# Second layer norm by rows and transposing DMAs, first w2t slice ahead of the stores, feed-forward scales behind the row product

## The chip, the cores and the metric

The kernel runs on one core of a Trainium2 chip. The metric is the device time of one execution in microseconds (us), the median of several runs. The engines are called PE (TensorE, matmuls), DVE (VectorE), ACT (ScalarE), POOL (GpSimd) and SP (SyncE, which here issues every DMA).

## The reference

An adaptive-layer-norm transformer block over x of 4 batches x 2048 tokens x 512 channels, all float32. Cut to what matters:

```
sa, ca, ga, sb, cb, gb = rows of (silu(c) @ wmod)            # one set for each batch
h = layernorm(x) * (1 + ca) + sa
x = x + ga * attention(h)          # linear attention by cumulative sums, group norm, Wo
h = layernorm(x) * (1 + cb) + sb
x = x + gb * ( fwht(silu(h W1^T) * (h W3^T)) W2^T )          # hidden width 2048
```

## The kernel before, in words

Each float32 product is made of three fp16 products: both factors are split into a high and a low fp16 half, and high x high, high x low and low x high are summed in a PSUM bank. That is why matmuls come in threes (L1912, L1914, L1916 for the hidden products, L1988, L1990, L1991 for the products with W2).

**Attention part (`phase1`, to about 760 us).** The 8192 tokens are 16 tiles of 512. Five calls follow each other: b = 0 with `prep="max"` (batch 0; peaks of the weights are found beside it), b = 1 and 2 with `prep="w13"` (W1 and W3 are scaled, combined and stored to DRAM beside it), b = 3 with `prep="w2"` (W2 is transformed beside it, slices of w2t come through `stage_a` and are multiplied on PE by `mixing_slice`, L1740), and b = 4 with `prep="none"` (the last output products). From tile 4 on the layer-normed rows are split into fp16 halves by rows and turned by one DMA per tile that transposes from SBUF to SBUF (L472, 1 MB); PE waits for it by `h1_in`. The tile's 3 x 4 row products (v, k, r) go by L1694 to L1696. `block_maxima` and `ffn_scales` on DVE, with an all-reduce over partitions on POOL between them (L721), give the scales of the feed-forward part; they are computed in the last tile of b = 0. When batch 0 is done, DVE aggregates its group-norm statistics (L1551) and PE sums them over partitions (L1768).

**Feed-forward part (from about 760 us).** Eight stages (`st`, `NS = 8`) of 1024 tokens. The hidden product and the product with W2 are done by a seven-product scheme for 2 x 2 blocks (Strassen's, in Winograd's form): the operand of the tokens consists of B11, B21, B22 and the sums T1 to T4 (`hop`, 7 x 4 x 512 fp16 on 128 partitions, 28 KB of each partition), that of the weights of A11 to S4. A stage has two halves (`hb = 2 * st + half`). A half is eight hidden steps (`hidden_step`, `it` 0 to 7, each 7 products of 6 matmuls, 128x512) and then `down`: seven products of 48 matmuls, 128x256, with the slices of W2, in the order A11, A12, S1, S2, S3, A22, S4; the first three come in an early part (3/4, `range(PAIRS - 1)`) and a late part, and `fourth` and `third` of the last hidden step (6 matmuls each, 128x512) lie between the early parts. The operand of the next stage is prepared during this one: SP loads two tiles of x1 into `xh`, DVE does their layer norm (`layer_norm2`), PE transposes them with 128x128 float32 transposes (L1702; `ln2_transposes`: four groups of four in hidden steps 1 to 4 of the second half, four more groups in its `down`), ACT scales and shifts them out of PSUM into `h_sum` (`modulate2`, L832), POOL makes the sums T1 to T4 (`combine_h`), and ACT and DVE write the high and low halves into `hop` (`high_h`, `low_h`, L1438).

**The queue of SP.** Every DMA is issued by SP in program order, each behind its wait. Weights of the hidden steps come one step at a time into three buffers (`load_w13`, L533; the load for step m + 3 waits for `p3_ready`, the end of `third` of step m). Slices of W2 come into four buffers (`load_w2`, L557): the slice of product i = 4 (the fifth) of a `down` waits for `q1_ready`, the end of the first product's late part, and so on. In the second half of a stage the last `load_w13` waits for `third` inside `down`, and the next entry is that slice.

Of the kernel before, what the change touches and what calls it, by code (L numbers as in the profile page):

```python
# [21 lines left out]
ALU = mybir.AluOpType  # L22
# [29 lines left out]
B11, B21, B22, T1, T2, T3, T4 = range(7)  # L52
W2_ORDER = (B11, B21, T1, T2, T3, T4, B22)
# [8 lines left out]
def adaln_block_kernel(nc, x, w_att, w13, w2t, c_t, w_mod, columns, identity, hadamard, mixing, out):  # L62
    with ExitStack() as ctx:
# [47 lines left out]
        xh = [place(49 + 8 * i, [P, TC, D]) for i in range(2)]  # L111
# [86 lines left out]
        def ln2_source(st, kk, j):  # L198

            return (xp if st == 0 else xh)[j % 2], kk + 2 * (j // 2)  # L200
# [40 lines left out]
        x1_dram = nc.dram_tensor("x1_scratch", [NT, P, TC * D], F32).ap()  # L241
        gate_b_dram = nc.dram_tensor("gate_b_scratch", [NB, 2, 2, TC, 64], F32).ap()
# [18 lines left out]
        watt_in = [sem(f"watt_in{i}") for i in range(4)]  # L261
        wmod_in = [sem(f"wmod_in{i}") for i in range(6)]
# [24 lines left out]
        h1_hi = sem("h1_hi")  # L287
        h1_done = sem("h1_done")
        h1_in = sem("h1_in")
        rows_done = sem("rows_done")  # L290
# [88 lines left out]
        def _(sp):  # L379
# [60 lines left out]
            def phase1(b, wo, prep, last=False):  # L440
                for t in range(TPB):
# [11 lines left out]
                    if prep == "w2":  # L453

                        sp.wait_ge(prep_lo, 2 * 3 * TPB)
                        waits(sp, had_ready, 4 * t)
                        sp.dma_start(stage_a.rearrange("p (a b) -> p a b", a=HC), w2_cols[t]).then_inc(prep2_in, 16)
# [5 lines left out]
                    elif prep != "none" and not (last and t == TPB - 1):  # L463

                        sp.wait_ge(h1_done, KC * (n + 2))
                        if not (last and t >= TPB - 2):
                            sp.dma_start(xa, x_tiles[n + 2]).then_inc(xa_in, 16)
                        else:
                            sp.sem_inc(passed, 1)
                        sp.wait_ge(r_ready, KC * n)  # L470
                        sp.sem_inc(passed, 1)
                        sp.dma_start_transpose(h1t[(t + 1) % 2].rearrange("p l i (k t) -> p (l i k) t", t=P),  # L472
                                               h_rows.rearrange("p l i d -> p (l i d)")).then_inc(h1_in, 16)
                    if prep != "none" and not last and t == 2:
                        sp.wait_ge(ln_done, TC * (n + 2))
                        sp.sem_inc(passed, 1)
# [39 lines left out]
                    if wo:  # L516
# [3 lines left out]
                                     ).then_inc(x1_out[t % 2], 16)  # L520
                        sp.wait_ge(x1_out[t % 2], 32 * (b - 1) + 16 * (t // 2 + 1))
                        if prep != "none" or t < 2:
                            sp.dma_start(xr[t % 2], x_tiles[n - 2]).then_inc(xr_in[t % 2], 16)
                    if prep == "w13":

                        sp.wait_ge(prep_lo, 2 * (n + 1))
                        sp.dma_start(w13_dram[4 * t:4 * t + 4, :, b - 1].rearrange("m p w -> p m w"),
                                     stage_h.rearrange("p (m w) -> p m w", m=4)).then_inc(prep_out, 16)
# [15 lines left out]
            with sp.Fori(1, 3) as b:  # L544
# [17 lines left out]

# [1537 lines left out]
```

## Time and profile before

| | us |
|---|---|
| median of 3 runs (2538.76 to 2539.88) | 2538.99 |
| the profiled execution's own time | 2539.5 |
| its span, first to last instruction | 2537.7 |
| PE busy | 2500.9 (99% of the span) |
| DVE busy | 1821.1 (72%) |
| ACT busy | 1091.9 (43%) |
| POOL busy | 971.1 (38%) |
| mean granted TensorE clock | 0.997 of full speed |
| chain that ended last: PE | 93% of the span |

The busy table says how long each engine had an instruction under way. The chain of waits follows the work back from the last instruction; where it names PE, PE was waiting for nobody. A matmul's duration in the trace (379 ns, 128x512) is longer than the distance from one start to the next (216 ns), since matmuls overlap; the distance is what one costs. A number in square brackets behind a timeline row is idle time of the engine before it and who ended it.

### The profile page before, as it was taken

Reading aid. Unit: us, or ns where it says so; the run is one execution under the profiler, and the core shown is the slowest. Engines: PE = TensorE matmul, PEld = TensorE weight load, DVE = VectorE, ACT = ScalarE, POOL = GpSimd, SP = SyncE. Lnnn points to the kernel's source line nnn. Section 1 sums busy time; section 2 is a strip of 40 time slices with the busy share of each in tenths; the row PEclk is TensorE's granted clock in tenths of the full one; section 3 lists DMA queues with packets and bytes.
Section 4 is the critical chain, followed back from the end, with each engine's and each line's share of the span. In section 5 each row is a group of like instructions: output and inputs, shape, how many; then the busy total and the mean of one; then the engine's idle time right before and its main releaser. Section 6 shows DMA issues by size and latency. Waiting matters only on the chain.

```text
span 2537.7 us, 37364 instructions
## 1 busy us (share of the span) xinstructions
PE 2500.9 (99%) x14384; PEld 1405.6 (55%) x14384; DVE 1821.1 (72%) x2254; ACT 1091.9 (43%) x1570; POOL 971.1 (38%) x692
## 2 busy tenths in 40 slices
PE   7999999999999999999999999999999999999999
PEld 2444444444444756657475665747566574756656
DVE  7888889978776676768567676756767675675655
ACT  3225535444465353444425344442534444253433
POOL 0113435346564344235234423523442352344323
PEclk9999999999999999999999999999999999999999
DMA  7353564646556325323532532353253235324321
GB/s 255 130 171 111 151 208 138 211 151 195 178 191 255 102 102 187 121 84 111 201 102 102 188 120 84 112 200 102 102 188 119 84 112 199 102 102 156 118 85 72
DMA packets 154520, 361.93 MB, mean 143 GB/s; under 512 B 56936, under 2 KB 72680, under 8 KB 146800
## 3 DMA queue, kind: packets, MB, share of 16 engines
q1 hardware_dynamic: 154352, 359.67, 41.8%
q8 instruction: 108, 1.77, 0.3%
q14 instruction: 60, 0.49, 0.1%
HBM read 287.26 MB, written 59.80 MB: 137 GB/s over the span
## 4 chain that ended last, share of the span: by engine, by line
PE 93%; POOL 3%; DMA 2%; issue 1%; DVE 1%; ACT 0%; SPq 0%; POOLq 0%; ACTq 0%; DVEq 0%
PE bank L1912 15%; PE bank L1914 15%; PE bank L1916 15%; PE bank L1991 8%; PE bank L1990 8%; PE bank L1988 8%; PE bank L1694 6%; PE bank L1696 6%; PE bank L1695 6%; PE bank L1871 1%; PE bank L1873 1%; PE bank L1872 1%; PE bank L1702 1%; POOL arena L739 1%; PE bank L1740 1%
## 5 line engine op out<-in xcount | busy, mean ns | idle before, releaser
L1912 PE MATMUL bank<-arena 128*128 128x512 f16 x1792 | 679.8, 379 | 0.7 <-ACT arena L799 0.7
L1914 PE MATMUL bank<-arena 128*128 128x512 f16 x1792 | 679.8, 379 | 0.0
L1916 PE MATMUL bank<-arena 128*128 128x512 f16 x1792 | 679.8, 379 | 0.0
L799 ACT ACTIVATE arena<-bank 128x512 f32<-128x512 f32 (+1 forms) x502 | 297.0, 596 | 861.2 <-PE bank L1916 696.7
L1988 PE MATMUL bank<-arena 128*128 128x256 f16 x1792 | 488.7, 273 | 0.0
L1991 PE MATMUL bank<-arena 128*128 128x256 f16 x1792 | 488.7, 273 | 0.0
L1990 PE MATMUL bank<-arena 128*128 128x256 f16 x1792 | 488.7, 273 | 0.0
L799 ACT ACTIVATE arena<-arena 128x512 f16<-128x512 f32 (+3 forms) x440 | 386.9, 923 | 126.6 <-POOL arena L770 39.8
L765 POOL TENSOR_TENSOR arena<-arena 128x512 f32<-128x512 f32 x64 | 95.1, 1485 | 608.8 <-DVE arena L1597 409.6
L1694 PE MATMUL bank<-arena 128*128 128x512 f16 x768 | 292.9, 381 | 7.2 <-DVE arena L1197 4.8
L1695 PE MATMUL bank<-arena 128*128 128x512 f16 x768 | 292.9, 381 | 0.0
L1696 PE MATMUL bank<-arena 128*128 128x512 f16 x768 | 292.8, 381 | 0.0
L1916 PEld LDWEIGHTS bank<-arena 128*128 128x128 f16 x1792 | 175.0, 98 | 211.7
L1912 PEld LDWEIGHTS bank<-arena 128*128 128x128 f16 x1792 | 175.0, 98 | 204.9 <-ACT arena L799 1.2
L1914 PEld LDWEIGHTS bank<-arena 128*128 128x128 f16 x1792 | 175.1, 98 | 203.5
L792 POOL TENSOR_TENSOR arena<-arena 128x512 f32<-128x512 f32 x128 | 160.8, 1269 | 133.0 <-DVE arena L1652 133.0
L1631 DVE TENSOR_TENSOR arena<-arena,bank 128x512 f32<-128x512 f32 x128 | 87.9, 687 | 151.7 <-PE bank L1916 151.7
L714 POOL TENSOR_TENSOR arena<-arena 128x512 f32<-128x512 f32 x64 | 88.1, 1382 | 278.4 <-DVE arena L1478 117.9
L1990 PEld LDWEIGHTS bank<-arena 128*128 128x128 f16 x1792 | 175.1, 98 | 25.8
L1988 PEld LDWEIGHTS bank<-arena 128*128 128x128 f16 x1792 | 175.0, 98 | 25.4
L1991 PEld LDWEIGHTS bank<-arena 128*128 128x128 f16 x1792 | 175.0, 98 | 20.6
L768 POOL TENSOR_TENSOR arena<-arena 128x512 f32<-128x512 f32 x64 | 87.5, 1367 | 253.2 <-DVE arena L1644 253.2
(170 smaller groups left out, 3554.4 us busy)
## 6 DMA issues: line engine op xcount, KB each, us to landing
arena<-w_scratch SPq DMA_DIRECT2D x128, 896.0 KB, 4.6
arena<-w_scratch SPq DMA_DIRECT2D x112, 512.0 KB, 3.5
arena<-x SPq DMA_DIRECT2D x32, 1024.0 KB, 5.9
arena<-x_scratch SPq DMA_DIRECT2D x30, 1024.0 KB, 6.9
x_scratch<-arena SPq DMA_DIRECT2D x16, 1024.0 KB, 3.9
w_scratch<-arena SPq DMA_DIRECT2D x8, 1792.0 KB, 8.8
arena<-w SPq DMA_DIRECT2D x8, 1024.0 KB, 4.9
arena<-w2t SPq DMA_DIRECT2D x8, 1024.0 KB, 7.7
```

Source lines behind the costliest of these rows:

```text
L765: nc.gpsimd.tensor_tensor(s3, x, y, ALU.subtract).then_inc(s_done, 1)
L792: nc.gpsimd.tensor_tensor(channels(x1[u], tp, h), channels(x1[u], tp, h), two_chunks(act1[tp]), ALU.add).then_inc(y_done, 1)
L799: return nc.scalar.activation(dst, src, ACT.Copy, scale=scale)
L1694: nc.tensor.matmul(psum, a_hi, b_hi, start=(i == 0), stop=False)
L1695: nc.tensor.matmul(psum, a_hi, b_lo, start=False, stop=False)
L1696: last = nc.tensor.matmul(psum, a_lo, b_hi, start=False, stop=(i == len(pairs) - 1))
L1912: nc.tensor.matmul(psum[:, :], buf[:, kk, 2 * w, :], hop[:, h, 2 * kk, :], start=(first and kk == 0), stop=False, skip_group_check=True)
L1914: nc.tensor.matmul(psum[:, :], buf[:, kk, 2 * w, :], hop[:, h, 2 * kk + 1, :], start=False, stop=False, skip_group_check=True)
L1916: end = nc.tensor.matmul(psum[:, :], buf[:, kk, 2 * w + 1, :], hop[:, h, 2 * kk, :], start=False, stop=(last and kk == 1), skip_group_chec ...
L1988: nc.tensor.matmul(out_half, hi, w[:, :, q, 0, :], start=(first and q == 0 and tc == 0), stop=False, skip_group_check=True)
L1990: nc.tensor.matmul(out_half, hi, w[:, :, q, 1, :], start=False, stop=False, skip_group_check=True)
L1991: end = nc.tensor.matmul(out_half, lo, w[:, :, q, 0, :], start=False, stop=(last and q == PAIRS - 1), skip_group_check=True)
```

## The change

1. **Second layer norm by rows (stages 1 to 7; stage 0 stays as it was).** The next stage's tokens come in four chunks of 2 x 128 rows (`load_chunk`, two buffers `xc`). DVE computes the statistics and applies `(x - mean) * (1 + cb)` and `* rstd + sb` with rows of `ab2` (broadcast from `rows2_scratch`); POOL makes the sums (`chunk_sums`), ACT and DVE write high and low fp16 halves into `rows2`; SP stores each chunk to `h_scratch` in DRAM (`store_chunk`, 896 KB). When the last chunk has landed, seven DMAs that transpose (`turn`, 512 x 512 fp16 each) bring B11, B21, T2, T1, T3, T4, B22 into `hop`. The groups of PE transposes, `modulate2`, `combine_h`, `high_h` and `low_h` of these stages are gone. PE waits at the next stage's first products for `hop_in` of each operand.
2. **w2t ahead of stores.** The first slice of w2t is loaded at the end of b = 2, ahead of the store of w13; and the load of `xr` now comes behind that store in all tiles of b = 1 and 2.
3. **Feed-forward scales behind the row product.** The last block maximum, `block_maxima` and the POOL all-reduce move from c = 1 to c = 2 of the last tile of b = 0; `ffn_scales` moves from c = 3 to behind `modulate_rows` of that tile, and is followed by two DVE operations that scale the rows of sb and 1 + cb. In b = 0 the load of x comes behind the transposing DMA. ACT waits in b = 1 for the rows' store before it writes `stage_h`.
4. SP's loop over b = 1, 2 is unrolled.

```diff
@@ SP, phase1
-                        if not (last and t >= TPB - 2):
+                        if not (last and t >= TPB - 2) and prep != "max":
                             sp.dma_start(xa, x_tiles[n + 2]).then_inc(xa_in, 16)
                         sp.wait_ge(r_ready, KC * n)
                         sp.dma_start_transpose(h1t[(t + 1) % 2]..., h_rows...).then_inc(h1_in, 16)
+                        if prep == "max":
+                            sp.dma_start(xa, x_tiles[n + 2]).then_inc(xa_in, 16)
+                    if prep == "w13" and b == 1 and t == 0:
+                        sp.wait_ge(rows_done, 3)
+                        sp.dma_start(rows2_dram, mod_rows[0:NB, SB * D:(CB + 1) * D]).then_inc(rows_out, 16)
...
+                    if prep == "w13":
+                        sp.wait_ge(prep_lo, 2 * (n + 1))
+                        if b == 2 and t == TPB - 1:
+                            sp.dma_start(stage_a.rearrange("p (a b) -> p a b", a=HC), w2_cols[0]).then_inc(prep2_in, 16)
+                        sp.dma_start(w13_dram[...], stage_h...).then_inc(prep_out, 16)
+                    if wo:
                         sp.wait_ge(x1_out[t % 2], 32 * (b - 1) + 16 * (t // 2 + 1))
                         if prep != "none" or t < 2:
                             sp.dma_start(xr[t % 2], x_tiles[n - 2]).then_inc(xr_in[t % 2], 16)
@@ SP, feed-forward part
+            def store_chunk(st, i):
+                g = TC * (st - 1) + i
+                sp.wait_ge(chunk_lo[g % 2], 3 * (g // 2 + 1))
+                if i == 0 and st > 1:
+                    for j in range(7):
+                        sp.wait_ge(hop_in[j], 16 * st)
+                sp.dma_start(h_dram[P * i:P * (i + 1)], rows2[g % 2].rearrange("p j k w -> p (j k w)")
+                             ).then_inc(chunk_out[g % 2], 16)
+            def turn(st, j):
+                if j == B11:
+                    for i in range(2):
+                        sp.wait_ge(chunk_out[i], 32 * st + 16)
+                sp.wait_ge(operand_used[j], HC * st)
+                at = T * STAGED.index(j)
+                sp.dma_start_transpose(hop[:, j], h_dram[:, at:at + T]).then_inc(hop_in[j], 16)
...
                     for m in range(HALF):
                         if HALF * hb + m + 3 < NS * HC:
                             load_w13(HALF * hb + m + 3)
+                        if half == 0 and m == 0 and more:
+                            load_chunk(st + 1, 0)
+                            load_chunk(st + 1, 1)
+                        if half == 0 and m == HALF - 1 and more:
+                            store_chunk(st + 1, 0)
+                            load_chunk(st + 1, 2)
+                        if half == 1 and m == 4 and more:
+                            store_chunk(st + 1, 2)
+                        if half == 1 and m == HALF - 1 and more:
+                            store_chunk(st + 1, 3)
...
-                    for r in range(7 * hb + 4, min(7 * hb + 11, 14 * NS)):
+                    if half == 1 and more:
+                        for j in (B11, B21, T2, T1, T3):
+                            turn(st + 1, j)
+                    for i, r in enumerate(range(7 * hb + 4, min(7 * hb + 11, 14 * NS))):
                         load_w2(r)
+                        if half == 1 and more and i < 2:
+                            turn(st + 1, (T4, B22)[i])
+                        if half == 0 and more and i == 5:
+                            store_chunk(st + 1, 1)
+                            load_chunk(st + 1, 3)
@@ DVE
-                            if prep == "max" and t == TPB - 1 and c == 1:
+                            if prep == "max" and t == TPB - 1 and c == 2:
                                 block_maxima()
...
-                            if prep == "max" and t == TPB - 1 and c == KC - 1:
-                                ffn_scales()
...
+                        if prep == "max" and t == TPB - 1:
+                            ffn_scales()
+                            for v in (SB, CB):
+                                row = mod_rows[0:NB, v * D:(v + 1) * D]
+                                nc.vector.tensor_scalar(row, row, float(v == CB), scale[0:NB, S_H2:S_H2 + 1], ALU.add, ALU.mult
+                                                        ).then_inc(rows_done, 1)
@@ DVE, feed-forward part: where the four chunks stand
+                if half == 0 and it == 1:
+                    chunk_statistics2(st, 0)
+                if half == 0 and it == 3:
+                    chunk_normalise(st, 0)
+                if half == 0 and it == 5:
+                    chunk_low_blocks(st, 0)
+                if half == 0 and it == 7:
+                    chunk_low_sums(st, 0)
...
+                if half == 1 and it == 6:
+                    chunk_low_sums(st, 3)
@@ PE
-                if hb % 2 == 1 and hb < 2 * NS - 1 and it >= 1 and it <= KC:
-                    ...
-                    ln2_transposes(st, 0, j, 5 + j % 2)
...
+                if turned:
+                    pe.wait_ge(hop_in[B11], 8 * hb + 16)
...
-                if more:
-                    for j in (2, 3):
-                        pe.wait_ge(h2_read, 2 * KC * (st + 1) + KC + j - 1)
-                        ln2_transposes(st + 1, 1, j, 1 + 2 * (j % 2))
```

The queue of SP at the end of a stage's second half, before: the loads of w13 (each waits for `p3_ready`), and then the slices of W2, each behind the product that frees its buffer.

```order
L533 DMA arena<-w13_scratch 128x3584 [waits p3_ready] x8
L557 DMA arena<-w2_scratch 128x2048 [waits q1_ready]
L557 DMA arena<-w2_scratch 128x2048 [waits q2_ready]
L557 DMA arena<-w2_scratch 128x2048 [waits q5_ready]
L557 DMA arena<-w2_scratch 128x2048 [waits q6_ready]
```

The same place in the changed kernel (three of the eight loads of w13 stand behind the store of chunk 2):

```order
L546 DMA arena<-w13_scratch 128x3584 [waits p3_ready] x3
L599 DMA h_scratch<-arena 128x3584 [waits chunk_lo1]
L611 DMA_TRANSPOSE arena<-h_scratch 128x4x512 [waits p1_ready,chunk_out1,chunk_out0]
L611 DMA_TRANSPOSE arena<-h_scratch 128x4x512 [waits p2_ready]
L611 DMA_TRANSPOSE arena<-h_scratch 128x4x512 [waits p6_ready]
L611 DMA_TRANSPOSE arena<-h_scratch 128x4x512 [waits p7_ready] x2
L570 DMA arena<-w2_scratch 128x2048 [waits q1_ready]
L611 DMA_TRANSPOSE arena<-h_scratch 128x4x512 [waits p4_ready]
L570 DMA arena<-w2_scratch 128x2048 [waits q2_ready]
L611 DMA_TRANSPOSE arena<-h_scratch 128x4x512 [waits p3_ready]
L570 DMA arena<-w2_scratch 128x2048 [waits q5_ready]
```

One store and five transposing DMAs now stand between the last load of w13 and the first slice of W2, and the first of the five waits until both chunk stores have landed.

POOL in the last tile of b = 0, before and then in the changed kernel; the two `ISA` rows without a wait stand ahead of the all-reduce and ahead of the next multiplication.

```order
L714 TENSOR_TENSOR arena<-arena 128x512 [waits n_done,state_done,r_read] x2
L721 ISA
L721 ISA arena<-arena 128x4 [waits block_peak]
L714 ISA
L714 TENSOR_TENSOR arena<-arena 128x512 [waits n_done,state_done,r_read] x2
```

```order
L780 TENSOR_TENSOR arena<-arena 128x512 [waits n_done,state_done,r_read] x3
L787 ISA
L787 ISA arena<-arena 128x4 [waits block_peak]
L780 ISA
L780 TENSOR_TENSOR arena<-arena 128x512 [waits n_done,state_done,r_read]
```

The all-reduce has moved from between the tile's second and third multiplication to between its third and fourth.

## Rows read from the trace of the kernel before

**Rows 1.** The page, busy us and share of the span.
```profile
PE 2500.9 (99%) x14384; PEld 1405.6 (55%) x14384; DVE 1821.1 (72%) x2254; ACT 1091.9 (43%) x1570; POOL 971.1 (38%) x692
```

**Rows 2.** Waits of PE: engine, line, releaser, us in total, times, longest us.
```profile
PE bank L1740 <- DMA arena<-w2t: 4.0, 1, 4.0
```

**Rows 3.** Windows, one stage: us, busy of PE, PEld, DVE, ACT, POOL, clock, DMA share, GB/s.
```profile
1014.00:1235.00 221.00, 221.00 (x1373) 134.49 (x1372) 149.98 (x178) 95.71 (x144) 83.29 (x58) 1.00 0.38 131
```

**Rows 4.** The same window, instructions of L1702 alone (PE, PEld).
```profile
1014.00:1235.00 221.00, 4.47 (x32) 3.81 (x32) 1.00 0.38 131
```

**Rows 5.** Timeline of PE, second half of stage 0: start, us, engine, line, op.
```profile
879.30 0.60 PE L1702 MATMUL bank<-arena 128*128 128x128 f32 x4
879.74 0.38 PE L1912 MATMUL bank<-arena 128*128 128x512 f16 x1
...
951.07 1.04 PE L1702 MATMUL bank<-arena 128*128 128x128 f32 x8
951.94 0.27 PE L1988 MATMUL bank<-arena 128*128 128x256 f16 x1
```

**Rows 6.** Timeline of PE, first matmul of the second `down` of stage 1.
```profile
1162.52 0.27 PE L1988 MATMUL bank<-arena 128*128 128x256 f16 x1
```

**Rows 7.** Timeline of SP's queue around it; a merged row ends with its last issue.
```profile
1134.22 35.34 SPq L533 DMA_DIRECT2D arena<-w_scratch  x5
1179.27 24.77 SPq L557 DMA_DIRECT2D arena<-w_scratch  x7
```

**Rows 8.** DMA issues: count, KB each, median us from issue to landing.
```profile
arena<-w_scratch SPq DMA_DIRECT2D x128, 896.0 KB, 4.6
arena<-w_scratch SPq DMA_DIRECT2D x112, 512.0 KB, 3.5
```

**Rows 9.** Timeline of SP's queue, transposing DMAs of 1 MB: behind a load of x, and alone.
```profile
597.80 7.57 SPq L472 DMA_TRANSPOSE arena<-arena  x1
...
642.79 4.88 SPq L472 DMA_TRANSPOSE arena<-arena  x1
```

**Rows 10.** Windows: first and fourth us of that last transpose; plain loads and stores.
```profile
643.00:644.00 1.00, 1.00 (x6) 0.49 (x5) 0.91 (x2) 0.73 (x2) 0.38 (x1) 1.00 0.02 8
646.00:647.00 1.00, 1.00 (x6) 0.49 (x5) 1.00 (x2) 0.69 (x1) 0.65 (x1) 1.00 1.16 218
537.00:538.00 1.00, 1.00 (x6) 0.43 (x5) 0.31 (x1) 0.00 (x0) 0.69 (x2) 1.00 1.04 426
```

**Rows 11.** Chain of waits: start, us, the first two mixing slices of w2t.
```profile
544.61 5.37 PE bank L1740 x8
...
593.14 3.43 PE bank L1740 x8
```

**Rows 12.** Windows, behind the wait for w2t and behind the waits at tile 4.
```profile
545.00:550.00 5.00, 5.00 (x9) 1.93 (x8) 2.00 (x3) 2.06 (x3) 0.00 (x0) 0.66 1.22 291
193.00:200.00 7.00, 7.00 (x35) 3.13 (x33) 6.06 (x11) 0.78 (x1) 0.00 (x0) 1.00 0.01 2
```

**Rows 13.** Timeline of PE, tile 4: its first matmul, and the sums over partitions.
```profile
182.47 0.39 PE L1694 MATMUL bank<-arena 128*128 128x512 f16 x1 [2.41 <-DMA arena<-arena]
192.44 0.35 PE L1768 MATMUL bank<-arena 128*128 128x1 f32 x2 [2.04 <-DVE arena L1551]
```

**Rows 14.** Timeline of POOL, last tile of batch 0.
```profile
173.92 1.20 POOL L721 PARTITION_ALL_REDUCE arena<-arena  x1 [6.08 <-issue]
182.61 2.49 POOL L714 TENSOR_TENSOR arena<-arena 128x512 f32<-128x512 f32 x2 [7.50 <-issue]
```

**Rows 15.** Timeline of DVE: first and last of the 17 operations of `ffn_scales`; L1551.
```profile
184.51 0.13 DVE L1333 COPY arena<-arena 128x1 f32<-128x1 f32 x1
187.69 0.16 DVE L1346 TENSOR_TENSOR arena<-arena 128x1 f32<-128x1 f32 x1
191.71 0.59 DVE L1551 BATCH_NORM_AGGREGATE arena<-arena 128x2 f32<-128x96 f32 x1 [0.15 <-DVE arena L1363]
```

**Rows 16.** Groups of one stage, 1014 to 1236: count, busy us, mean ns, idle before.
```profile
L1438 DVE TENSOR_TENSOR arena<-arena 128x2048 f16<-128x2048 f32 x2 | 6.0, 2991 | 4.4 <-ACT arena L799 4.4
```

More of the change, by code:

```diff
@@ L543, in _ @@
             phase1(0, False, "max")
-            with sp.Fori(1, 3) as b:
+            for b in range(1, 3):
                 phase1(b, True, "w13")
@@ L789, in _ @@
                     for j, (u, h) in enumerate(((0, 0), (1, 1), (1, 0), (0, 1))):
+                        if more and half == 0 and j == 1:
+                            chunk_power(st + 1, 2)
+                            chunk_sums(st + 1, 1)
                         for tp in range(2):
@@ L1052, in high_hidden @@
                 if it == HALF + 1:
-                    if next_st:
-                        for j in range(2):
-                            modulate2(next_st, 1, j, 1 + 2 * (j % 2))
                     sums(q, pair)
@@ L1113, in _ @@
                         hidden_step(hb, it)
+                        if more:
+                            chunk_turn(st + 1, half, it)
+                    if half == 0 and more:
+                        chunk_high_blocks(st + 1, 1)
                     for tp in range(2):
@@ L1116, in _ @@
                         copy(up0[tp], chain_b[tp][:, :]).then_inc(q1_copied, 1)
-                    if half == 1 and more:
-                        for j in range(2, KC):
-                            modulate2(st + 1, 1, j, 1 + 2 * (j % 2))
-                    if half == 1 and more:
-                        high_h_blocks(st + 1, 1)
                     for tp in range(2):
@@ L1124, in _ @@
                         copy(up1[tp], chain_b[tp][:, :]).then_inc(v2_copied, 1)
-                    if half == 1 and more:
-                        high_h_sums(st + 1, 1)
                     for tp in range(2):
@@ L1129, in _ @@
                         copy(u3_b[tp], chain_b[tp][:, :]).then_inc(v3_copied, 1)
+                    if half == 0 and more:
+                        chunk_high_sums(st + 1, 1)
         @block.vector
@@ L1669, in _ @@
                         gate_rows(hb, 0, tp, up0[tp], 0)
-                    if half == 1 and more:
-                        low_h(st + 1, 1)
+                    if half == 0 and more:
+                        chunk_low_blocks(st + 1, 1)
+                        chunk_statistics2(st + 1, 2)
                     for tp in range(2):
@@ L1677, in _ @@
                         gate_rows(hb, 1, tp, u3_b[tp], 1)
+                    if half == 0 and more:
+                        chunk_low_sums(st + 1, 1)
+                        chunk_normalise(st + 1, 2)
                     for tp in range(2):
```

233 lines of the change are left out of this document (167 added, 66 removed).

## The prediction

> **What bounds the kernel now.** I read the busy table first: PE is busy for 2500.9 us of a span of 2537.7 [rows 1]. The list of PE's waits comes next. In the feed-forward part it has almost nothing; in the attention part the wait for the first slice of w2t stands out, 4.0 us [rows 2]. In the windows of a whole stage PE is busy in every microsecond at full clock, while DVE is busy for 150 of 221 us [rows 3]. So there only two things count: matmuls that leave PE's own queue, and new waits of PE. Work that moves to DVE, ACT, POOL or the DMA costs nothing as long as PE finds its operand ready. The profiled execution took 2539.5 us, 0.5 above the median; the sum is made against it.
>
> **The transposes that go.** A group of four float32 transposes starts at 879.30 and the next product at 879.74: 0.44 us. Eight of them in `down` take 951.94 - 951.07 = 0.87 [rows 5]. A stage has 32 [rows 4], four groups in the hidden steps and twice two in `down`: 4 x 0.44 + 2 x 0.87 = 3.5 us. Seven stages have them: **-24.5 us**. It all lies on the path, because PE is the path.
>
> **What takes their place: seven turns in the queue of SP.** All of it is counted from T, the start of the second `down` of a stage, 1162.52 in stage 1 [rows 6].
> - The last load of w13 is issued at the end of the merged row, 1134.22 + 35.34 = 1169.56, less its 0.33 issue: T + 6.7. It waits for `third`, in `down`, and stays in front of everything new.
> - The store of chunk 3 is issued behind it at about T + 7.1. The load ahead lands 4.6 us after its issue [rows 8], T + 11.3; the store has as many bytes (0.92 MB) and needs 2.1 us more at the 426 GB/s of a busy window [rows 10]: landed at T + 13.4. The first turn waits for that.
> - Five turns of 512 KB follow, each t us, 1.2 us after the first issue (a transpose issued at 642.79 moves next to nothing before 644 [rows 9, 10]).
> - Only then comes the slice of W2 for the fifth product. Now it is issued at 1179.27, T + 16.7 [rows 7]. It is 512 KB and lands in 3.5 us alone [rows 8], some 2.1 us after the bytes ahead of it: T + 13.4 + 1.2 + 5t + 2.1 = T + 16.7 + 5t.
> - PE needs it, without transposes, after 192 matmuls of 0.109 and 12 of 0.216 us (four products, `fourth` and `third`): T + 23.5.
>
> PE stalls for **5t - 6.8 us in each of seven stages**. The sixth and seventh slices have one turn each ahead of them and 5.2 us of product to cover it, and the turns themselves land well before the next stage, at T + 39: no further stall.
>
> The price t is not in the trace, since no DMA transposes from DRAM there. The nearest row is the transpose from SBUF to SBUF: 1 MB alone holds SP for 4.88 us, and 7.57 behind a load of x [rows 9], moving 218 GB/s [rows 10]; half of that is t = 2.44, or 3.8 crowded. The other end is a plain transfer at 426 GB/s: t = 1.25, no stall. Twice 218 is 436, just about the plain peak: from SBUF to SBUF each byte crosses SBUF's side twice, from DRAM once, so the row speaks for less than 2.44, but does not show that the crossing is the limit and not the turning. I take the middle, t = 1.85: 2.4 us a stage, **+16.8 us**.
>
> The Trainium skill, "DMA: Bandwidth & Descriptors", section "Latency and other measured facts", gives a DMA transpose an effective 261 GB/s. By that estimate t is 2.0, the stall 3.2, and this term +22.4 instead of +16.8.
>
> **The clock.** Behind the wait of 4.0 us for w2t the granted clock of the next five microseconds is 0.66, a mixture of the two levels; behind the wait of 2.0 at tile 4 it stays 1.00 [rows 12, 13]. A stall of 2.4 I count without it, one of over 4 with another 1.9.
>
> **w2t ahead of the stores.** The wait of 4.0 goes [rows 2]: the load no longer queues behind 1.8 MB of w13 and 1 MB of xr. The mixing slice behind it takes 5.37 us, the next one 3.43 [rows 11]; at full clock the first should too: -1.9. Together **-6.0**. Late next is nothing: the load of xr that is pushed back is used two tiles later, about 80 us.
>
> **Scales behind the row product.** Before, tile 4 has two waits, 2.41 and 2.04 [rows 13]. The first goes: the block maximum of c = 1 leaves the path of `low_rows`, and the transpose no longer follows a load of x (7.57 against 4.88 [rows 9]). But POOL's all-reduce sits between idle times of 6.08 and 7.50 us that nothing else explains [rows 14], and it now stands behind c = 2 of the tile instead of c = 1. I work out (estimates): multiplication of c = 2 done at 174.4, as its inputs from DVE and ACT allow, all-reduce at 180.5, the last multiplication at 189.2 instead of 183.9, bn_stats and L1551 (now ending at 192.3 [rows 15]) at 191.9. PE reaches the sums about 2.4 us earlier, at 187.6, and waits 4.5. Then `ffn_scales` (184.51 to 187.85 [rows 15]) and two small operations stand behind `modulate_rows`, ahead of tile 4's first k x v: 2.3 us more wait. 6.8 against 4.45: **+2.4**, bounds -4.5 (POOL's idle is only what the profile can't see) and +5.
>
> **DVE, ACT, POOL.** Of DVE, the layer norm and `low_h` go (L1438 alone 6.0 us a stage for half of its work [rows 16]) and twice as many scale operations on rows and the same subtractions come: some 9 us more a stage, 159 of 218. They are spread over the hidden steps, where each step of 9.1 us has little of DVE idle. I allow 0.3 us a stage, **+2**; from 0 to 1.5 a stage. ACT loses eight `modulate2`, POOL keeps the same sums: nothing.
>
> **The sum.** -24.5 + 16.8 - 6.0 + 2.4 + 2 = -9.3: 2539.5 - 9.3 = 2530.2 for the profiled execution, 2529.7 for the median.
>
> **The rivals.**
> 1. *The turns run as fast as plain loads.* t up to 1.5, no stall or 0.7. For it: the factor of two above. Against: no row of a transpose over 218 GB/s. 2529.7 - 16.8 = 2513, with the small terms at their best 2508. The Trainium skill, "Advanced Engine Details and Errata", section "X-Bar Transpose (TRN2)", says "TRN2 transpose DMAs are as fast as regular DMAs"; by that rule this rival is the outcome.
> 2. *The slice of W2 is late behind the turns: slower.* Mechanism: five turns at the SBUF rate, t = 2.44, hold the fifth product's slice back until T + 28.9; the stall is 5.4 us, the clock falls behind it, 1.9: 7.3 x 7 = 51. -24.5 + 51 - 6.0 + 2.4 + 2 = +25: 2564. At t = 3.8 it is 12.2 + 1.9 a stage, +73: 2612. It decides from a stall of 3.7 us a stage (26.1 / 7), t = 2.1. For it: the only transposes in the trace. Against: their double crossing.
> 3. *The change doesn't free PE*: DVE's crowded steps make PE wait in the hidden steps for `c22_done` or the copies behind it, 1.5 us a stage, with the turns as forecast: +8.5, 2538. Against: DVE still waits for PE and ACT in each step.
>
> **How the numbers follow.** Forecast (t 1.5 to 2.1) 0.33, rival 1 0.25, rival 2 0.35 (0.1 of it beyond t = 2.6), rival 3 0.07. A measurement of this kernel can tell 0.2%, 5.1 us, from no change. Faster: rival 1 and nearly all of the forecast, 0.54; the same: the forecast's upper edge and rival 3, 0.09; slower 0.37. The range runs from rival 1, 2508, to rival 2 with t a little above 2.44, 2568. The faster cases' own range is 2508 to 2534.
>
> **What would show it.** The list of PE's waits should have one entry of the W2 products for the load of w2_scratch, seven times, about 2.4 us each: that is the step that decides. The issues of the turns in SP's queue give t directly, the distance of the second `down`'s start to the first turn should be 13.4. The stages should be 218.4 us plus the stall. No L1702 in stages 1 to 7; no wait of L1740's line; waits of about 4.5 and 2 us at tile 4, with a granted clock under 1 behind them. The forecast is wrong if the turns land in under 1.4 or over 2.1 us each, if the chunk store lands elsewhere than at T + 13.4, or if PE waits in the hidden steps.

## The result, and the profile after

The changed kernel takes 2710.93 us (median of 4 runs, 2705.39 to 2713.21), the kernel before 2538.88 us (4 runs, 2538.02 to 2539.88). The ratio is 1.067, 95% interval 1.066 to 1.0686: 172 us slower. The forecast was 2529.7 us with a range of 2508 to 2568, so direction and range were both missed. The profiled execution took 2712.5 us, with a span of 2710.7.

First the busy table of the changed kernel and the head of its chain of waits, the lines that answer to [rows 1]:

```profile
PE 2534.2 (93%) x14160; PEld 1401.3 (52%) x14160; DVE 1853.7 (68%) x2382; ACT 1058.8 (39%) x1570; POOL 991.5 (37%) x762
...
PE 78%; DMA 6%; DVE 5%; POOL 4%; SPq 3%; ACT 2%; issue 2%; POOLq 0%; ACTq 0%; DVEq 0%
```

There are 224 matmuls fewer, the 7 x 32 transposes, and still PE is busy for 33 us more. A matmul's busy time grows when the clock falls, so this table already says that two things were lost: waits (99% busy became 93%) and clock. The list of PE's waits (engine, line, releaser, us in total, times, longest) names the first:

```profile
PE bank L2188 <- DMA arena<-w_scratch: 58.1, 7, 9.2
PE bank L2188 <- ACT arena L891: 35.4, 7, 5.1
PE bank L2105 <- DVE arena L1814: 34.2, 7, 7.6
PE bank L2105 <- ACT arena L891: 16.1, 7, 2.3
...
PE bank L1961 <- DVE arena L1734: 5.6, 1, 5.6
```

Four new waits, each in seven stages, 143.8 us together. Only the first was in the prediction, at 16.8. Line L2188 is the first matmul of a W2 product (L1988 of before), L2105 the first of a hidden product (L1912 of before). The wait for w2t [rows 2] is gone. Windows of the changed kernel, one stage, the five microseconds behind each of the four waits, and one stretch without a wait (columns as in [rows 3]):

```profile
985.00:1232.00 247.00, 226.47 (x1344) 134.03 (x1344) 155.38 (x196) 90.94 (x144) 85.95 (x68) 0.96 0.47 147
1029.00:1034.00 5.00, 5.00 (x16) 1.85 (x15) 3.26 (x6) 2.73 (x5) 0.71 (x1) 0.67 0.31 63
1034.00:1039.00 5.00, 5.00 (x25) 2.29 (x24) 3.66 (x5) 4.25 (x7) 3.10 (x3) 1.00 0.31 124
1102.00:1107.00 5.00, 5.00 (x24) 3.59 (x25) 4.93 (x6) 0.43 (x1) 2.75 (x2) 0.50 0.01 3
1179.00:1184.00 5.00, 5.00 (x17) 1.96 (x16) 2.48 (x4) 2.49 (x4) 0.00 (x0) 0.66 0.88 316
1232.00:1237.00 5.00, 4.71 (x23) 3.28 (x24) 0.00 (x0) 0.00 (x0) 0.00 (x0) 0.50 1.13 273
```

A stage lasts 246 to 247 us instead of 222. The first row is the stage, the third is the stretch without a wait. Behind every wait the clock is at 0.50 to 0.67 (0.50 is the lower of its two levels, 1.2 of 2.4 GHz), and 1.00 again soon after. Counted from 1.00, the four windows lose 5 x (0.33 + 0.50 + 0.34 + 0.50) = 8.4 us a stage, 58 us in seven.

What PE waits for is read from the timelines around each wait, stage 1. The four ends of waiting, on PE:

```profile
1028.85 0.57 PE L2105 MATMUL bank<-arena 128*128 128x512 f16 x1 [4.47 <-DVE arena L1814]
...
1101.99 0.40 PE L2188 MATMUL bank<-arena 128*128 128x256 f16 x1 [5.06 <-ACT arena L891]
...
1178.57 0.39 PE L2105 MATMUL bank<-arena 128*128 128x512 f16 x1 [2.30 <-ACT arena L891]
...
1232.29 0.37 PE L2188 MATMUL bank<-arena 128*128 128x256 f16 x1 [8.88 <-DMA arena<-w_scratch]
```

Behind the first stands DVE, which itself stood at the statistics of the new chunk:

```profile
1024.82 1.42 DVE L1552 BATCH_NORM_STATS2 arena<-arena 128x6 f32<-128x512 f32 x2 [6.56 <-DMA arena<-x_scratch]
...
1028.12 0.68 DVE L1814 TENSOR_TENSOR arena<-arena,bank 128x512 f32<-128x512 f32 x1
```

Behind the second and the third stands ACT, first at rows that DVE has not normalised, then at a sum of POOL that stands behind POOL's four new chunk sums (L852 to L858, 1169.87 to 1173.31, 3.4 us):

```profile
1100.52 0.94 ACT L891 ACTIVATE arena<-arena 128x512 f16<-128x512 f32 x2 [5.93 <-DVE arena L1571]
1101.36 1.07 ACT L891 ACTIVATE arena<-bank 128x512 f32<-128x512 f32 x2
...
1176.39 1.06 ACT L891 ACTIVATE arena<-arena 128x1024 f16<-128x1024 f32 x1 [4.21 <-POOL arena L836]
```

Behind the fourth is SP's queue: the reloads of x1 (L621) and the chunk loads (L589) at the head of the stage, which also explain the first wait, and the turns (L611) at its end:

```profile
1012.91 0.81 SPq L621 DMA_DIRECT2D arena<-x_scratch  x2
1016.64 0.32 SPq L546 DMA_DIRECT2D arena<-w_scratch  x1
1017.01 0.96 SPq L589 DMA_DIRECT2D arena<-x_scratch  x2
...
1206.77 0.43 SPq L599 DMA_DIRECT2D h_scratch<-arena  x1
1214.95 12.48 SPq L611 DMA_TRANSPOSE arena<-h_scratch  x5
1227.48 0.58 SPq L570 DMA_DIRECT2D arena<-w_scratch  x1
```

The second `down` of this stage starts at T = 1199.69. The store of the last chunk is issued at T + 7.1, as worked out, the first turn at T + 15.3 (not 13.4), five turns take 12.48 us (2.5 each, not 1.85; in stages 0 and 2 to 4 they take 11.4 to 12.2), the slice of W2 is issued at T + 27.8, and PE goes on at T + 32.6. It had been ready at 1232.29 - 8.88 = T + 23.7 (23.5 in the prediction). The merged row of the five turns, one by one:

```profile
1214.95 3.03 SPq L611 DMA_TRANSPOSE arena<-h_scratch  x1
1218.03 2.44 SPq L611 DMA_TRANSPOSE arena<-h_scratch  x1
1220.52 2.16 SPq L611 DMA_TRANSPOSE arena<-h_scratch  x1
1222.73 2.42 SPq L611 DMA_TRANSPOSE arena<-h_scratch  x1
1225.19 2.24 SPq L611 DMA_TRANSPOSE arena<-h_scratch  x1
```

### The profile page after: what moved, and what is told of

Read it like the earlier page. It is cut to its first block, busy times and chain, and to the rows that moved or that the text cites. A ratio compares the mean times of both kernels' runs of the same rounds, so it can differ in the third digit from the quotient of the medians.

```text
span 2710.7 us, 37011 instructions
## 1 busy us (share of the span) xinstructions
PE 2534.2 (93%) x14160; PEld 1401.3 (52%) x14160; DVE 1853.7 (68%) x2382; ACT 1058.8 (39%) x1570; POOL 991.5 (37%) x762
## 4 chain that ended last, share of the span: by engine, by line
PE 78%; DMA 6%; DVE 5%; POOL 4%; SPq 3%; ACT 2%; issue 2%; POOLq 0%; ACTq 0%; DVEq 0%
PE bank L2105 13%; PE bank L2109 13%; PE bank L2107 13%; PE bank L1887 6%; PE bank L1889 6%; PE bank L1888 6%; PE bank L2188 5%; PE bank L2190 5%; PE bank L2191 5%; SPq L611 3%; DMA h_scratch<-arena 2%; DMA arena<-x_scratch 2%; PE bank L2064 2%; PE bank L2065 2%; PE bank L2066 2%
## 5 line engine op out<-in xcount | busy, mean ns | idle before, releaser
L2105 PE MATMUL bank<-arena 128*128 128x512 f16 x1792 | 688.6, 384 | 50.3 <-DVE arena L1814 34.2
L891 ACT ACTIVATE arena<-bank 128x512 f32<-128x512 f32 (+1 forms) x502 | 296.6, 595 | 933.1 <-PE bank L2109 651.3
L2188 PE MATMUL bank<-arena 128*128 128x256 f16 x1792 | 503.9, 281 | 93.5 <-DMA arena<-w_scratch 58.1
L2190 PE MATMUL bank<-arena 128*128 128x256 f16 x1792 | 503.7, 281 | 0.0
L2191 PE MATMUL bank<-arena 128*128 128x256 f16 x1792 | 502.8, 281 | 0.0
L891 ACT ACTIVATE arena<-arena 128x512 f16<-128x512 f32 (+5 forms) x496 | 398.4, 841 | 204.0 <-POOL arena L836 77.3
L831 POOL TENSOR_TENSOR arena<-arena 128x512 f32<-128x512 f32 x64 | 97.1, 1517 | 619.8 <-DVE arena L1786 449.6
L2105 PEld LDWEIGHTS bank<-arena 128*128 128x128 f16 x1792 | 176.9, 99 | 269.6 <-DVE arena L1814 37.6
L884 POOL TENSOR_TENSOR arena<-arena 128x512 f32<-128x512 f32 x128 | 171.1, 1339 | 325.9 <-DVE arena L1839 325.8
L2109 PEld LDWEIGHTS bank<-arena 128*128 128x128 f16 x1792 | 177.2, 99 | 217.2 <-issue 10.7
L2107 PEld LDWEIGHTS bank<-arena 128*128 128x128 f16 x1792 | 177.2, 99 | 208.8 <-issue 7.4
L2188 PEld LDWEIGHTS bank<-arena 128*128 128x128 f16 x1792 | 180.6, 101 | 127.7 <-issue 59.8
L2190 PEld LDWEIGHTS bank<-arena 128*128 128x128 f16 x1792 | 180.5, 101 | 30.4
L2191 PEld LDWEIGHTS bank<-arena 128*128 128x128 f16 x1792 | 180.9, 101 | 25.9
L780 POOL TENSOR_TENSOR arena<-arena 128x512 f32<-128x512 f32 x64 | 88.2, 1384 | 279.0 <-DVE arena L1663 112.9
L1824 DVE SCALAR_TENSOR_TENSOR arena<-arena 128x512 f32<-128x512 f32 x128 | 147.6, 1153 | 22.7 <-ACT arena L1172 22.7
```

The costliest lines, as they stand in the source:

```text
L884: nc.gpsimd.tensor_tensor(channels(x1[u], tp, h), channels(x1[u], tp, h), two_chunks(act1[tp]), ALU.add).then_inc(y_done, 1)
L891: return nc.scalar.activation(dst, src, ACT.Copy, scale=scale)
L1824: nc.vector.scalar_tensor_tensor(out=x, in0=x, scalar=un_up, in1=act0, op0=ALU.mult, op1=ALU.mult).then_inc(hid0_done, 1)
L2105: nc.tensor.matmul(psum[:, :], buf[:, kk, 2 * w, :], hop[:, h, 2 * kk, :], start=(first and kk == 0), stop=False, skip_group_check=True)
L2107: nc.tensor.matmul(psum[:, :], buf[:, kk, 2 * w, :], hop[:, h, 2 * kk + 1, :], start=False, stop=False, skip_group_check=True)
L2109: end = nc.tensor.matmul(psum[:, :], buf[:, kk, 2 * w + 1, :], hop[:, h, 2 * kk, :], start=False, stop=(last and kk == 1), skip_group_chec ...
```

## The experiments

Twelve kernels were run. Four take one cause each out of the changed kernel, one is another way for the same cause, two put two parts of the change alone into the kernel before, two combine, one looks for the rest, and two measure the turns. "Before" was 2538.4 to 2538.9 us beside all of them.

**e1: the slice of W2 behind one turn.**

```
-                        for j in (B11, B21, T2, T1, T3):
-                            turn(st + 1, j)
+                        turn(st + 1, B11)
...
-                        if half == 1 and more and i < 2:
-                            turn(st + 1, (T4, B22)[i])
+                        if half == 1 and more and i < 3:
+                            for j in ((B21,), (T2,), (T1, T3, T4, B22))[i]:
+                                turn(st + 1, j)
```

> Edit: in the second half of a stage only the first turn (B11) stands ahead of the slice of W2 that the fifth product of `down` needs; the other six go behind it, between the later slices. Theory A (the slice is late behind five turns of 2.4 us, and TensorE pays the wait and its clock after it): of the 8.3 us wait before the last W2 products 7 are gone, with some 2.5 us of clock each, so about 2711 - 7 x 10.8 = 2635 us; the other three new waits of a stage stay as they are. Theory B (the store of the last chunk and the transposing transfers slow every transfer beside them, wherever they stand in the queue): the wait moves to the first hidden step of the next stage, whose operands now land later, and the time falls by less than 20 us, above 2690. Theory C (one wait drives all others by setting the phase of the stage): the other waits fall away with it, near 2560.

Measured: 2652.8 us (2650.3 to 2657.5), 58 us less. The wait for w_scratch left the list; another one grew:

```profile
PE bank L2105 <- DVE arena L1814: 48.9, 7, 8.2
```

This was 34.2. PE reaches the next stage's start sooner, while SP's queue still ends with the same seven turns, so the chunk loads come later against PE. The waits fell by 58.1 - 14.7 = 43.4 us, the time by 58. The other 15 us, 2.1 a stage, are put down to the clock by subtraction here and in the next experiments; the mean granted clock rose with it, from 0.967 to 0.977 (0.976 in e2, 0.975 in e3, 0.970 in e4). Theory A named the cause and overlooked what came late next. The turns now land close to where the next stage starts, and still no wait for them is in the list.

**e5: the last chunk's store ahead of the last hidden weights** (two lines exchanged in SP's queue; the turns' order kept).

> Edit: the store of the last chunk is issued ahead of the last hidden weights of the half instead of behind them; the turns' order is unchanged. Theory A (the whole chain store, five turns, slice of W2 stands in one queue, and what starts it is the slot of the last hidden weights, not the rows): the chain starts a hidden step earlier, some 10 us or more, and covers the 8.3 us wait: about 2635 us, as with the slice first. Theory B (the chunk itself is ready only then, since VectorE's last block of rows comes late): the wait for the rows holds SP and with it the hidden weights; the time stays within 15 us of 2711 or rises.

Measured: 2665.3 us (2657.9 to 2673.4), 46 us less. The wait for w_scratch is 21.1 us, 7 times, at most 4.0. The first turn moved up by 6.9 us, to T + 8.4, but the five turns took 13.8 us instead of 12.5, now beside the load of hidden weights. The time of the store matters as theory A has it; the edit gained 46 us where 76 had been expected.

**e2: chunk loads at the head of the stage.**

```
+                if more:
+                    load_chunk(st + 1, 0)
+                    load_chunk(st + 1, 1)
                 if st > 0:
                     sp.wait_ge(y_out[0], 32 * st)
```

> Edit: the first two chunk loads of a stage stand at the head of the stage in SP's queue, ahead of its waits for the output stores and of the reload of 2 MB of x1. Theory A (VectorE waits 6.6 us for the chunk because its load is queued behind x1, and TensorE waits 4.5 us for VectorE in the second hidden step, with some 2.3 us of clock): 7 x 6.8 = 48 us less, about 2663 us, and no wait for the low parts near 36 us into the stage. Theory B (VectorE has no slack there anyway, its added rows alone make the step too long): TensorE's wait shrinks by a third at most, above 2695.

The two loads leave their old place behind the first load of w13. Measured: 2659.3 us (2657.6 to 2667.5), 52 us less; 2663 had been expected. In the list of waits L2105 <- DVE L1814 fell from 34.2 to this:

```profile
PE bank L2105 <- DVE arena L1814: 1.0, 1, 1.0
```

So DVE had room for its rows; it was only made to wait for them at the wrong place.

**e3: ACT's copies first** (`chunk_high_blocks(st + 1, 1)` moved from ahead of the copies of q1 to behind them).

> Edit: ScalarE copies the first products of `down` (q1) ahead of the high parts of the second chunk instead of behind them. Theory A (ScalarE stands 5.9 us at the second chunk's rows, which VectorE has not normalised, while banks that TensorE needs wait behind it): the 5.1 us wait of the first half's `down` goes, with 2.5 to 3 us of clock: 7 x 8 = 56 us less, about 2655 us. Theory B (VectorE's normalising itself is late, and its own d11 sum stands behind it): VectorE's part of the chain stays, the wait changes its releaser from ScalarE to VectorE and keeps most of its length; above 2690.

Measured: 2654.4 us (2650.9 to 2656.3), 57 us less. The wait L2188 <- ACT L891 of 35.4 us left the list, and nothing took its place. The 21 us beyond the wait are 3.0 a stage; behind this wait the clock had been 0.50.

**e4: GpSimd's chunk sums a hidden step later** (steps 3 and 5 for 2 and 4; the work of ACT, DVE and the store moved along).

> Edit: in the second half of a stage GpSimd forms the second layer norm's difference blocks one hidden step later each (steps 3 and 5 for 2 and 4), with ScalarE's and VectorE's part of them and the store of the third chunk moved along. Theory A (GpSimd's chunk sums stand ahead of the hidden sums in step 2, and TensorE waits 2.3 us for ScalarE's copy behind them, with the clock at 0.66 in the 5 us after it): 7 x (2.3 + 1.7) = 28 us less, about 2683 us. Theory B (GpSimd has no slack in any step of the half, so the wait moves one step on with the work): same time within 6 us, and the wait stands one hidden step later.

Measured: 2685.0 us (2684.2 to 2687.4), 26 us less. L2105 <- ACT L891 fell from 16.1 to 1.3.

**e6: the four edits together.**

> Edit: the four edits together: slice of W2 behind one turn only, first two chunk loads at the head of the stage, ScalarE's q1 copies first, GpSimd's sums a step later. Theory A (the four waits of a stage and the clock behind them are the whole of the loss, and they add): every new wait goes, and what is left is the transposes' 24.5 us and the attention part's 4.7 us gained: 2538.6 - 29.2 = about 2509 us, faster than before; by the sum of the single edits from 2711 (58, 51, 56, 28) 2518. Theory B (the turns or the added row work cost something of their own, by queue, memory or a shared port, in waits too short to be listed): 2530 or more although no wait over 1 us is left.

Measured: 2518.0 us (2516.8 to 2522.2), ratio to before 0.992, interval 0.9907 to 0.9937. The four single gains, 58 + 52 + 57 + 26 = 193, are the gain of the four together, 2710.9 - 2518.0 = 193. That they agree to the microsecond is chance: each median has a spread of several us, and the 58 of e1 had been cut by 14.7 us of a wait that e2's edit takes away. None of the four long waits is left; of feed-forward waits the list has these:

```profile
PE bank L2105 <- DMA arena<-w_scratch: 4.6, 4, 2.0
...
PE bank L2105 <- DVE arena L1814: 1.0, 1, 1.0
PE bank L2105 <- ACT arena L891: 0.9, 1, 0.9
```

The version is faster than before by 21 us, 0.8%. It holds the other two parts of the change too, 6.0 us gained and 3.9 lost (p1 and p2), so the second layer norm by rows brings some 19 us of the 24.5 that it removes, once almost nothing waits for it.

**p1: w2t ahead of the stores, alone on the kernel before.**

> Edit to the kernel before alone: the first load of w2t stands ahead of the store of the last hidden weights, and that store ahead of the reload of x. Theory A (the mixing slice waits 4.0 us for this load, and the clock of 0.66 over the 5 us after it costs 1.9 us): 2538.6 - 6 = about 2532.6 us, ratio 0.9977. Theory B (the store that is now later holds the next step's stage, or the wait stands with its rival just behind): within 2 us of before.

Measured: 2532.9 us (11 runs), ratio 0.9976, interval 0.9967 to 0.9985: 6.0 us less, the term of the prediction. The interval allows 3.8 to 8.4, so the agreement to the digit is luck; the two parts of the term are in the trace, for the wait for w2t is gone and the first mixing slice takes 3.43 us as the next one did [rows 11].

The same two traces tell something of the clock. Tile 4's first wait is 2.41 us in the kernel before and 2.48 in p1, whose attention part up to there is unchanged. These are the five microseconds behind it, in the kernel before and in p1 (columns as in [rows 3], the clock stands ahead of the DMA share):

```profile
182.47:187.47 5.00, 5.00 (x24) 2.28 (x25) 3.14 (x16) 0.78 (x1) 2.49 (x2) 1.00 0.94 352
181.34:186.34 5.00, 5.00 (x16) 1.98 (x17) 2.86 (x15) 0.26 (x1) 2.49 (x2) 0.66 0.94 359
```

The clock stays at 1.00 in the one and is 0.66 in the other.

**p2: scales behind the row product, alone on the kernel before.**

> Edit to the kernel before alone: the second all-reduce and the maxima of blocks one chunk later, the feed-forward scales behind the row product, and x's load behind the transposing one. Theory A (GpSimd pays a fixed 6 to 8 us around the all-reduce wherever it stands, and it now stands nearer to the work that TensorE needs): the 2.4 us wait at tile 4 goes and one of 5.6 us comes, with its clock: 1.3 to 4 us slower, about 2541 us, ratio 1.0005 to 1.0016. Theory B (the move does what its place suggests, scales that are needed late leave the path): up to 4 us faster, 2534.6.

Measured: 2542.8 us (11 runs), ratio 1.0015, interval 1.0006 to 1.0024: 3.9 us more. The wait of 2.41 [rows 13] is gone, that of 2.04 is 5.4 here, and the clock over the five microseconds behind it is 0.67, where it was 1.00 before [rows 12]. The wait of 2.3 us that the prediction saw for `ffn_scales`, ahead of tile 4's first k x v, is in neither list. In the changed kernel the wait at the sums is 5.64, for DVE, which itself waits for GpSimd, whose timeline shows the same two idle times as [rows 14], the second one longer:

```profile
178.47 0.39 POOL L787 PARTITION_ALL_REDUCE arena<-arena  x1 [5.92 <-issue]
188.54 1.25 POOL L780 TENSOR_TENSOR arena<-arena 128x512 f32<-128x512 f32 x1 [9.69 <-issue]
189.83 0.69 DVE L1482 BATCH_NORM_STATS2 arena<-arena 128x6 f32<-128x512 f32 x1 [7.16 <-POOL arena L780]
```

**e8: e6 with the all-reduce, the maxima and the scales in their place of before.** The order of x's load and the scaling of the second layer norm's rows stay as changed.

> Edit: the four edits together as above, and in the attention part the second all-reduce, the maxima of blocks and the feed-forward scales in their place of before. Theory A (moving the scales costs what it cost alone, 3.9 us, and adds to the rest): 2518.0 - 3.9 = about 2514 us, and the 5.6 us wait at tile 4 goes. Theory B (with the rows scaled by the same numbers behind them, the place no longer matters): within 1.5 us of 2518.

Measured: 2516.2 us (2511.9 to 2518.9), ratio 0.991, interval 0.9897 to 0.9924. The interval overlaps that of e6, so the 1.8 us between them are not shown. The wait at tile 4 did not go, it is 4.0 us: the one of 2.4 ahead of it went, PE came that much sooner, and what it waits for did not. Theory A was wrong there.

**e9: e8, and the first hidden weights at the very head of the stage.**

```
+                load_w13(HC * st + 3)
                 if more:
                     load_chunk(st + 1, 0)
```

> Edit: as the run before, and the first hidden weights of a stage are loaded at its head, ahead of the chunk loads and of the waits for the output stores. Theory A (the 4.6 us in which TensorE still waits for hidden weights come from their place behind 3 MB of reloads, and with them gone every term of the prediction but the turns' is left): 2514 - 4.6 = about 2509 us; by the terms, 2538.9 - 24.5 (transposes) - 6.0 (w2t) = 2508.4 us. Theory B (VectorE and GpSimd are then next): 2513 or more, with a wait for one of them in the hidden steps.

Measured: 2538.7 us (11 runs), 22 us more than e8. The weights' buffer comes free only after the stage's first hidden step, and everything behind the load waits with it:

```profile
1200.78 2.21 SPq L664 DMA_DIRECT2D out<-arena  x2
1213.93 0.34 SPq L546 DMA_DIRECT2D arena<-w_scratch  x1
1214.32 0.94 SPq L589 DMA_DIRECT2D arena<-x_scratch  x2
```

PE's list shows the wait of the hidden step for DVE again, 18.0 us in seven, and 4.9 more in six for ACT. With the 3.0 us of short waits that e8 had, that is 20 us more of waits for 22 us of time. This was my mistake in the edit and tells nothing for theory B, but it repeats e2 from the other side: the same chunk loads, late by a different cause, bring back the same wait.

**e10: ordinary loads in place of the turns.** The same 512 KB are read from the same place and written untransposed. The hidden products of stages 1 to 7 then multiply rows in the wrong layout; all instructions stay.

```
-                sp.dma_start_transpose(hop[:, j], h_dram[:, at:at + T]).then_inc(hop_in[j], 16)
+                sp.dma_start(hop[:, j], h_dram[:, at:at + T].rearrange("(k p) t -> p k t", p=P)).then_inc(hop_in[j], 16)
```

> Edit to the changed kernel alone: each turn becomes an ordinary load of the same 512 KB from the same place in memory, untransposed, so the operands of the hidden products hold the rows in the wrong layout; the order in the queue is kept. Theory A (the transposing itself makes a turn 2.4 us, where an ordinary load of 512 KB moves in 1.25 us by the rate of 426 GB/s): the slice of W2 comes 5 x 1.15 = 5.7 us earlier, the wait falls from 8.3 to 2.6 us, and the time by 7 x (5.7 + 1.5 of clock) = 50 us, to about 2661. Theory B (a turn is bound by reading what was just written, or by its bytes, whatever its layout): the wait stays within 1.5 us of 8.3 and the time within 12 us of 2711.

Measured: 2676.9 us (2672.0 to 2679.2), 34 us less. SP's queue and PE in stage 1:

```profile
1208.53 3.57 SPq L611 DMA_DIRECT2D arena<-h_scratch  x5
1212.14 1.16 SPq L570 DMA_DIRECT2D arena<-w_scratch  x1
```

```profile
1220.23 0.37 PE L2188 MATMUL bank<-arena 128*128 128x256 f16 x1 [3.21 <-DMA arena<-w_scratch]
```

From the first turn's issue to PE's go, five turns and the slice, 3.15 MB, take 1220.23 - 1208.53 = 11.7 us here and 1232.29 - 1214.95 = 17.3 us with transposing, 269 against 181 GB/s. The difference of 5.6 us is theory A's 5.7. Over seven stages the wait fell from 58.1 to 25.8. The clock gave little or nothing back (32 us of wait, 34 of time): behind a wait of 3.2 us the matmuls still take 0.42 us instead of 0.27. So of the 8.3 us some 4.6 are the price of transposing. The rest would have been there with ordinary loads too: bytes, and a late start.

**e11: two turns ahead of the slice** (e1 with B21 moved ahead as well).

> Edit to the kernel with the slice of W2 behind one turn (2652.8 us): two turns stand ahead of it instead of one. Theory A (the wait is a sum in one queue: a turn of 2.4 to 3 us each, against a reserve that the run with one turn left at some 0.5 us): TensorE waits 2 to 2.6 us seven times, 14 to 18 us, and 0 to 1 us of clock each: 2667 to 2678. Theory B (the rates adjust, since the queue is not what limits the landing): no wait, within 5 us of 2653.

Measured: 2656.8 us (2644.7 to 2658.7) against 2652.8 for e1, no difference that these runs tell. The wait is there, but smaller than theory A gave:

```profile
PE bank L2189 <- DMA arena<-w_scratch: 7.0, 7, 1.8
```

That is 1.0 us a stage. In stage 1 one turn holds SP for 3.13 us in e1 and two for 4.97, so the second added 1.84 and not 2.4. That belongs to this run: in the changed kernel the second of five holds SP for 2.44 us, as long as the others behind it. And the wait of L1814 is 4.3 us shorter than in e1, which gives more than half of the 7.0 back.

## Why the prediction was wrong, step by step

- **The transposes, -24.5: right, as far as the other terms are.** 224 matmuls are gone; no run takes them out alone. By the terms e6 should be 24.5 + 6.0 - 3.9 = 26.6 us faster than before (p1 and p2 measured the last two); it is 20.9, and the 6.5 us of short waits left in its feed-forward part make up the difference. The stages say the same: one takes 219.4 us in e6, the mean of six by the distance of the last chunk's store, and 221.9 before; with 0.9 us of short waits in each, that is 3.5 a stage for the transposes, the term as forecast.
- **w2t ahead, -6.0: right**, 6.0 in p1 (3.8 to 8.4).
- **Scales, +2.4: right in sign and in the wait at the sums, wrong in half of its working**; 3.9 in p2 (1.5 to 6.1). The wait at the sums was 5.4 to 5.6, predicted 4.5. The wait of 2.3 for `ffn_scales` did not come, so PE's waits at tile 4 grew by 1.0 us in p2 and not by 2.4; the clock behind the longer wait, 0.67 over five microseconds or 1.7 us, stands in for it. That the total came near is luck.
- **The turns' stall, 5t - 6.8: the right mechanism, every size too small.** The step that chose t = 1.85, the middle between the SBUF row and a plain transfer, failed: t was 2.3 to 2.5, close to the 2.44 that the row of the SBUF transpose gave. The argument that its bytes cross SBUF twice, so that a turn from DRAM should be faster, had no row of its own behind it, and it did not hold. The step that landed the store at T + 13.4 failed by 1.9 us: it took 8.2 us from issue to landing, and I had taken the bytes by the peak rate. The slice took 4.8 us from its issue to PE's go, where my sum left 3.3. So 8.3 us came, where even rival 2 with t = 2.44 had 5.4. Rival 2 was what happened, with its place and its releaser; its price was too low.
- **The clock, 0: failed.** "A stall of 2.4 I count without it" rested on one wait of 2.04 with a clock of 1.00 behind it [rows 12, 13]. Here 2.3 us already cost 0.34 of the five microseconds after it. The two windows beside p1 show that the length of a wait does not settle it. The sum without it is 2538.9 - 24.5 + 143.8 - 6.0 + 3.9 = 2656.1; the 55 us that are left to 2710.9 agree with the 58 us of the windows.
- **DVE, ACT, POOL, +2: the step that failed most.** 85.7 us of waits and their share of the clock. I counted busy time (159 of 218 us on DVE), wrote that a step leaves DVE little idle time, and put 0.3 us a stage on it without working out what each operation waits for. ACT and POOL stood at nothing, because their work did not grow; the waits with ACT, and with POOL ahead of it, as releaser came to 35.4 + 16.1 us. But e2, e3 and e4 each took a wait away and left the work as it was. What cost time was the place of three operations in an in-order queue: a chunk's statistics ahead of its load's landing, ACT's high parts ahead of copies that PE needed, POOL's chunk sums ahead of the hidden sums. Rival 3 had the releasers nearly right ("the copies behind it") and 1.5 us a stage where 12.2 came.

Where the sources differed: the Trainium skill, "Advanced Engine Details and Errata", section "X-Bar Transpose (TRN2)", has transposing DMAs as fast as regular ones. e10 speaks against it here: same bytes, same queue, 11.7 against 17.3 us. The Trainium skill, "DMA: Bandwidth & Descriptors", section "Latency and other measured facts", has an effective 261 GB/s for a DMA transpose with a non-contiguous middle dimension and some 350 to 400 for the contiguous case. Five turns, 2.62 MB in 12.48 us of the queue, are 210 GB/s, and 230 in the fastest of the stages read (11.4 us). The figure of 261 was nearer than my middle, but still on the cheap side.

What stays open: what bounds a turn, since no run varied its size, and only e5 changed what moves beside it (13.8 us for five); what decides whether the clock falls behind a wait of 2 to 3 us; and what sets the time of the sums at tile 4, where e8 with the scales in their old place still waits 4.0 us, about the 2.41 + 2.04 of before.

## What to carry to other kernels

When work moves to an engine with idle time, busy shares don't tell whether it fits. For each moved instruction write down what it waits for, when that lands, and what stands behind it in the same queue; here 12.2 us of PE's waits a stage came from three operations that waited a few microseconds in front of others. When the bound engine is at 99%, a wait of it can be paid twice, once as a wait and once as clock: by a third to three quarters more in e1 to e4, by little or nothing in e9 and e10. And when a price must be chosen between a measured row of a near relative and an argument for something cheaper, take the row.

## What was not expected of the hardware

- The clock fell behind shorter waits than [rows 12, 13] suggested: 0.66 over the five microseconds behind 2.30 us, 0.67 behind 4.47, 0.50 behind 5.06 and 8.88. The single edits took 1.6 (e4), 2.1 (e1), 2.6 (e2) and 3.0 us (e3) a stage beyond the wait itself. Behind 2.41 and 2.48 us in the same place it was once 1.00 and once 0.66.
- A turn from DRAM cost what half a transpose from SBUF to SBUF cost [rows 9], 2.3 to 2.5 us for 512 KB. The queue issued an ordinary load in 0.7 us (3.57 for five) and was held by the transposing one for 2.5 (12.48 for five).
- GpSimd stood idle for 9.69 us behind an all-reduce of 0.39 us, and for 5.92 us ahead of it. What fills these times no run here shows.
